# A prologue that streams tile by tile, with the first scores inside it and the normalised tokens transposed by the DMA

**Trace summary.** The page is one execution under the profiler, slowest core; times in us unless marked ns, Lnnn a source line. Parts: engine busy times, 40 slices in busy tenths (PEclk is TensorE's granted clock), DMA queues, the critical chain, the costliest instruction groups (busy, mean ns, idle before and its releaser), DMA issues.

```text
span 837.9 us, 9306 instructions; the slowest of 8 cores (836.1 to 837.9 us)
## 1 busy us (share of the span) xinstructions
PE 754.7 (90%) x3840; PEld 353.4 (42%) x3840; DVE 258.6 (31%) x292; ACT 146.3 (17%) x212; POOL 12.7 (2%) x25
## 2 busy tenths in 40 slices
PE   0045999999999999999999999999999999999997
PEld 0034444444444444444444444444444444444443
DVE  4478112002002011115411551155114511451146
ACT  1876620210310300110011001100110011001100
POOL 6000000000000000000000000000000000000000
PEclk9975899999999999999999999999999999999999
DMA  8999999996000065824500340035003410000027
GB/s 227 244 107 102 119 108 104 121 101 77 1 1 1 1 88 76 103 36 74 71 8 1 66 74 12 1 67 73 12 1 61 71 20 1 0 2 0 1 109 293
DMA packets 82888, 55.16 MB, mean 66 GB/s; under 512 B 78160, under 2 KB 78160, under 8 KB 82272
## 3 DMA queue, kind: packets, MB, share of 16 engines
q0 software_dynamic: 2976, 27.30, 23.9%
q1 hardware_dynamic: 79872, 27.28, 17.2%
HBM read 46.17 MB, written 27.26 MB: 88 GB/s over the span
## 4 chain that ended last, share of the span: by engine, by line
PE 87%; DVE 4%; issue 3%; ACT 3%; DMA 2%; POOL 0%; DVEq 0%; ACTq 0%; POOLq 0%
PE ps L269 13%; PE ps L310 10%; PE ps L331 10%; PE ps L312 10%; PE ps L329 10%; PE ps L345 10%; PE ps L348 10%; PE ps L295 7%; PE ps L297 7%; DMA x_sb<-x 2%; ACT ps L435 1%; DVE scr L535 1%; DVE arena L546 1%; ACT scr L490 1%; DVE arena L541 1%
## 5 line engine op out<-in xcount | busy, mean ns | idle before, releaser
L345 PE MATMUL ps<-arena 128*128 128x512 bf16 x384 | 145.5, 379 | 8.5 <-ACT scr L490 4.3
L310 PE MATMUL ps<-xnT,arena 128*128 128x512 bf16 x384 | 145.5, 379 | 1.8 <-DVE x_sb L571 1.8
L329 PE MATMUL ps<-xnT,arena 128*128 128x512 bf16 x384 | 145.5, 379 | 0.0
L331 PE MATMUL ps<-xnT,arena 128*128 128x512 bf16 x384 | 145.5, 379 | 0.0
L312 PE MATMUL ps<-xnT,arena 128*128 128x512 bf16 x384 | 145.5, 379 | 0.0
L622 DVE TENSOR_TENSOR arena<-scr,ps 128x1024 bf16<-128x1024 f32 x48 | 58.6, 1221 | 281.5 <-ACT scr L490 281.5
L348 PE MATMUL ps<-arena 128*128 128x512 bf16 x384 | 145.5, 379 | 0.0
L629 DVE SCALAR_TENSOR_TENSOR x_sb<-ps,x_sb 128x1024 f32<-128x1024 f32 x96 | 117.6, 1225 | 50.7 <-PE ps L348 50.6
L490 ACT ACTIVATE scr<-ps 128x1024 f32<-128x1024 f32 x48 | 49.2, 1024 | 421.1 <-PE ps L331 421.1
L269 PE MATMUL ps<-arena,xnT 128*128 128x512 bf16 x512 | 113.3, 384 | 0.0
L295 PE MATMUL ps<-arena 128*128 128x512 bf16 x256 | 96.3, 376 | 5.7 <-ACT arena L421 4.5
(11 more groups left out here) (46 smaller groups left out, 311.3 us busy)
## 6 DMA issues: line engine op xcount, KB each, us to landing
x_sb<-x POOLq DMA_DIRECT2D x8, 1024.0 KB, 17.4
o<-x_sb SPq DMA_DIRECT2D x16, 512.0 KB, 2.8
wg_bf<-wg POOLq DMA_DIRECT2D x4, 1536.0 KB, 81.8
wu_bf<-wu POOLq DMA_DIRECT2D x4, 1536.0 KB, 95.6
wd_bf<-wd POOLq DMA_DIRECT2D x4, 1536.0 KB, 174.0
arena<-wg_bf SPq DMA_TRANSPOSE x48, 3.8
arena<-wu_bf SPq DMA_TRANSPOSE x48, 3.8
arena<-wd_bf SPq DMA_TRANSPOSE x24, 5.2
```

Of the source, the lines that this page charges most:

```text
L310: te.matmul(base[:, 0:512], lg, xnT_sl(dc, th * 1024, 512), start=st_, stop=sp_)
L329: te.matmul(base[:, 1024:1536], lu, xnT_sl(dc, th * 1024, 512), start=st_, stop=sp_)
L331: ins = te.matmul(base[:, 1536:2048], lu, xnT_sl(dc, th * 1024 + 512, 512), start=st_, stop=sp_)
L345: te.matmul(ps03[:, q5 * 1024: q5 * 1024 + 512], lh, wdT_sl(b2, hcb * 1024, 512), start=st_, stop=sp_)
```

**Starting point.**

| | before |
|---|---|
| median of 3 executions | 839.57 us (839.34 to 950.69) |
| profiled execution | 839.4 us, span of the slowest core 837.9 us (all cores 836.1 to 837.9) |
| busy: TensorE / VectorE / ScalarE | 754.7 / 258.6 / 146.3 us |
| TensorE busy from 0 to 20, 20 to 40, 40 to 60, 60 to 80 us | 0.0, 1.0, 6.8, 12.0 us |
| granted TensorE clock in the same stretches | 1.00, 1.00, 0.84, 0.50 |
| granted clock from 90 to 100 us, from 100 us to the end | 0.95, 1.00 |
| moved by DMA from 0 to 20, 20 to 40, 40 to 60 us | 222, 252, 113 GB/s |
| transposing DMAs of the weights, issue to landing, median | 3.8 us (512x128, 96 of them), 5.2 us (1024x128, 24) |
| TensorE's waits from 80 us on, by releaser | 4.5 + 1.2 us before the token products, 4.3 + 4.1 us before down, 1.8 us before gate, 2.7 us before xn's transposes |

**Computes.**

```python
# x: (8, 2048, 1024) f32; w_gate, w_up: (3072, 1024) i32; w_down: (1024, 3072) i32
xn = (x - mean(x)) / sqrt(var(x) + 1e-5)              # over the last axis
# attention
logp = log_softmax(xn); p = exp(logp)
neg_ent = sum(p * logp, -1)
cross = einsum('bid,bjd->bij', p, logp)
attn = softmax(-(neg_ent[:, :, None] - cross), -1)
att = einsum('bij,bjd->bid', attn, xn)
# feed-forward, weights scaled by 1/127
h = silu(xn @ wg.T) * (xn @ wu.T)
out = x + att + h @ wd.T
```

**Patch.**

- VectorE takes all statistics, one tile per step: statistics of tile k, p of tile k-1, normalisation of tile k straight to bf16, evacuation of p's transpose of tile k-1. ScalarE's exponential reads x itself, with scale and bias.
- The normalised tokens are transposed by one DMA per tile on SyncE's queue, SBUF to SBUF, and no longer by TensorE and ScalarE.
- 32 of the 64 scores are issued inside the prologue, from step 4 on, as tiles come in; 24 of them before the last transpose of p. The other two groups of queries are scored behind the first and second products.
- x comes on GpSimd's queue in 16 loads of one tile (before: 8 of two).
- The weights are laid out by block on the host, and GpSimd's queue casts them from HBM straight into SBUF, once a block's buffer is free. The copies in HBM and the transposing weight loads are gone.
- The product with the tokens uses three matmuls of 342, 342 and 341 columns, with the denominator as a column of ones beside the tokens. The feed-forward rotates over the PSUM banks with another order of waits.

```diff
...
 H = 3072
 NT = T // 128
 NDC = D // 128
-NHC = H // 128
 HBLK = 4
-NBLK = NHC // HBLK
+NBLK = H // 128 // HBLK
+NPASS = HBLK * 2
 NSG = 4
-NPAIR = NT // 2
+XT = D + 2
...
-PRE = 12
+UNITS_AT = {
+    4: [(0, 0), (1, 0)], 5: [(2, 0), (3, 0)],
+    6: [(4, 0), (5, 0)], 7: [(6, 0), (7, 0)],
+    8: [(0, 1), (8, 0)], 9: [(1, 1), (9, 0)],
+    10: [(2, 1), (10, 0)], 11: [(3, 1), (11, 0)],
+    12: [(4, 1), (12, 0)], 13: [(5, 1), (13, 0)],
+    14: [(6, 1), (14, 0)], 15: [(7, 1), (15, 0)],
+    16: [(j, 1) for j in range(8, 16)],
+}
+UNITS = [u for k in sorted(UNITS_AT) for u in UNITS_AT[k]]
+NEARLY = len(UNITS)
+UNITS += [(j, i) for i in (2, 3) for j in range(NT)]
+UNIT_NO = {u: n for n, u in enumerate(UNITS)}
...
     x_hbm = nc.dram_tensor("x", [T, D], F32, kind="ExternalInput").ap()
-    wg_hbm = nc.dram_tensor("wg", [H, D], I32, kind="ExternalInput").ap()
-    wu_hbm = nc.dram_tensor("wu", [H, D], I32, kind="ExternalInput").ap()
-    wd_hbm = nc.dram_tensor("wd", [D, H], I32, kind="ExternalInput").ap()
+    wg_hbm = nc.dram_tensor("wg", [NBLK * 128, NDC * 512], I32,
+                            kind="ExternalInput").ap()
+    wu_hbm = nc.dram_tensor("wu", [NBLK * 128, NDC * 512], I32,
+                            kind="ExternalInput").ap()
...
-    wg_bf = nc.dram_tensor("wg_bf", [H, D], BF16, kind="Internal").ap()
-    wu_bf = nc.dram_tensor("wu_bf", [H, D], BF16, kind="Internal").ap()
-    wd_bf = nc.dram_tensor("wd_bf", [D, H], BF16, kind="Internal").ap()
...
-        scr32 = sb("scr32", [128, 4096], F32)
+        pT_gu = sb("pT_gu", [128, NDC * T], BF16)
+        ex_hd = sb("ex_hd", [128, 2 * NT * 512], BF16)
+        xntok = sb("xntok", [128, NT * XT], BF16)
+        scr = sb("scr", [128, 2 * D], F32)
         ptile = sb("ptile", [128, 2 * D], BF16)
         sb_id = sb("sb_id", [128, 128], BF16)
...
+        def att_bank(ii):
+            return 2 + 3 * (ii % 2)
+        def score_bank(n):
+            return (0, 1, 6, 7)[n % 4] if n < NEARLY else n % 2
+        def score_before(n):
+            return n - 4 if n < NEARLY + 2 else n - 2
+        def tr_p_bank(t):
+            return (4 + t % 2) * 1024
...
-        def last_ps03_pass(b):
...
-        @block.gpsimd
...
-                g.dma_start(
-                    out=x_sb[:, q * 2 * D:(q + 1) * 2 * D].rearrange(
-                        "p (t d) -> p t d", t=2),
-                    in_=x_r[:, q * 2:(q + 1) * 2, :]).then_inc(s_x[q], 16)
-            for r in range(0, H, 768):
-                g.dma_start(out=wg_bf[r:r + 768, :],
-                            in_=wg_hbm[r:r + 768, :]).then_inc(s_cast, 16)
-                g.dma_start(out=wu_bf[r:r + 768, :],
-                            in_=wu_hbm[r:r + 768, :]).then_inc(s_cast, 16)
-            for r in range(0, D, 256):
-                g.dma_start(out=wd_bf[r:r + 256, :],
-                            in_=wd_hbm[r:r + 256, :]).then_inc(s_cast, 16)
         @block.sync
         def _(sy):
...
-                h0 = b * 512
...
-                for dc in range(NDC):
-                    sy.dma_start(
-                        out=wgT_sl(b2, dc * 512, 512),
-                        in_=wg_bf[h0:h0 + 512, dc * 128:(dc + 1) * 128],
-                        transpose=True).then_inc(s_gu[b2], 16)
-                    sy.dma_start(
-                        out=wuT_sl(b2, dc * 512, 512),
-                        in_=wu_bf[h0:h0 + 512, dc * 128:(dc + 1) * 128],
-                        transpose=True).then_inc(s_gu[b2], 16)
...
-                    sy.wait_ge(s_att, NT)
-                else:
-                    sy.wait_ge(s_m5, (b - 1) * NT)
-                for hcb in range(HBLK):
-                    sy.dma_start(
-                        out=wdT_sl(b2, hcb * 1024, 1024),
-                        in_=wd_bf[:, h0 + hcb * 128: h0 + (hcb + 1) * 128],
-                        transpose=True).then_inc(s_wd[b2], 16)
+            for t in range(NT):
+                sy.wait_ge(s_xnc, t + 1)
+                sy.dma_start(
+                    out=dc_view(xnT[:, :], t), in_=xtok_sl(t, 0, D),
+                    transpose=True).then_inc(s_xnTd[t], 16)
             for tt in range(NT):
                 sy.wait_ge(s_acc, (NBLK - 1) * NT + tt + 1)
                 sy.dma_start(out=o_r[:, tt, :], in_=xs(tt)).then_inc(s_out, 16)
             sy.wait_ge(s_out, NT * 16)
+        @block.gpsimd
+        def _(g):
+            g.dma_start(out=xs(0), in_=x_r[:, 0, :]).then_inc(s_x[0], 16)
+            g.dma_start(out=sb_id[:, :], in_=id_hbm[:, :]).then_inc(s_id, 16)
+            for t in range(1, NT):
+                g.dma_start(out=xs(t), in_=x_r[:, t, :]).then_inc(s_x[t], 16)
+            for b in range(NBLK):
+                o = (b % 2) * 8192
+                rows = slice(b * 128, (b + 1) * 128)
+                if b < 2:
+                    g.wait_ge(s_m1, len(UNITS))
+                else:
+                    g.wait_ge(s_m3, (b - 1) * NPASS)
+                g.dma_start(out=pT_gu[:, o:o + 4096],
+                            in_=wg_hbm[rows, :]).then_inc(s_gu[b % 2], 16)
+                g.dma_start(out=pT_gu[:, o + 4096:o + 8192],
+                            in_=wu_hbm[rows, :]).then_inc(s_gu[b % 2], 16)
+                if b < 2:
+                    g.wait_ge(s_att, NT)
+                else:
+                    g.wait_ge(s_m5, (b - 1) * NT)
+                o = HBLK * T + (b % 2) * HBLK * D
+                g.dma_start(out=ex_hd[:, o:o + HBLK * D],
+                            in_=wd_hbm[rows, :]).then_inc(s_wd[b % 2], 16)
...
-            def transp_xn(t):
-                q = t % 2
-                if t == 0:
-                    te.wait_ge(s_id, 16)
-                te.wait_ge(s_xnc, t + 1)
-                if t >= 2:
-                    te.wait_ge(s_xnTe, t - 1)
-                for dc in range(NDC):
-                    ins = te.transpose(
-                        ps_bf[:, q * 1024 + dc * 128:q * 1024 + dc * 128 + 128],
-                        xntok_sl(t, dc * 128, 128), sb_id[:, :])
-                ins.then_inc(s_xnTr, 1)
             def transp_p(t):
...
                 te.wait_ge(s_pc, t + 1)
                 if t >= 2:
                     te.wait_ge(s_pTe, t - 1)
                 for dc in range(NDC):
-                    ins = te.transpose(
-                        ps_bf[:, 2048 + q * 1024 + dc * 128:
...
+                    o = tr_p_bank(t) + dc * 128
+                    ins = te.transpose(ps_bf[:, o:o + 128],
+                                       p_sl(t, dc * 128, 128), sb_id[:, :])
                 ins.then_inc(s_pTr, 1)
...
+            def score(n):
+                j, i = UNITS[n]
+                te.wait_ge(s_xnTd[j], 16)
+                te.wait_ge(s_pTe, 4 * i + 4)
+                if score_before(n) >= 0:
+                    te.wait_ge(s_m1e, score_before(n) + 1)
+                for dc in range(NDC):
+                    ins = te.matmul(bank(score_bank(n)),
+                                    xnT_sl(dc, j * 128, 128),
+                                    pT_sl(dc, i * 512, 512),
+                                    start=(dc == 0), stop=(dc == NDC - 1))
                 ins.then_inc(s_m1, 1)
...
-                    if ii == 0:
...
-                    for jc in range(NT):
-                        lhsT = sc_sl(jc, isub * 128, 128)
-                        st_ = (jc == 0)
-                        sp_ = (jc == NT - 1)
-                        te.matmul(attA, lhsT, xntok_sl(jc, 0, 512),
-                                  start=st_, stop=sp_)
-                        te.matmul(attB, lhsT, xntok_sl(jc, 512, 512),
-                                  start=st_, stop=sp_)
-                        ins = te.matmul(den, lhsT, ones_bf[:, :],
-                                        start=st_, stop=sp_)
-                    ins.then_inc(s_att, 1)
...
+            def attend(ii):
+                sg, isub = ii // 4, ii % 4
+                bk = att_bank(ii)
+                te.wait_ge(s_m1e, 1 + max(UNIT_NO[j, sg] for j in range(NT)))
+                if ii >= 2:
+                    te.wait_ge(s_ate, ii - 1)
...
+                for j in range(NT):
+                    lhsT = ex_sl(sg, j, isub * 128, 128)
+                    st_, sp_ = j == 0, j == NT - 1
+                    te.matmul(bank(bk, C3), lhsT, xtok_sl(j, 0, C3),
+                              start=st_, stop=sp_)
+                    te.matmul(bank(bk + 1, C3), lhsT, xtok_sl(j, C3, C3),
+                              start=st_, stop=sp_)
+                    ins = te.matmul(bank(bk + 2, C3 - 1), lhsT,
+                                    xtok_sl(j, 2 * C3, C3 - 1),
+                                    start=st_, stop=sp_)
+                ins.then_inc(s_att, 1)
+            def gate_up(b, ps_no):
+                idx = b * NPASS + ps_no
+                hcb, th = ps_no // 2, ps_no % 2
+                if ps_no == 0:
...
+                if ps_no >= 2:
                     te.wait_ge(s_hact, idx - 1)
```

(322 more changed lines are left out.)

266 lines of the change are left out of this document (57 added, 209 removed).

**Effect.** Change in run time: -6.6%.

| | before | after |
|---|---|---|
| median | 840.11 us | 784.2 us |
| ratio to before, 95% interval | | 0.9336 (0.9314 to 0.9357) |
| span of the profiled slowest core | 837.9 us | 781.0 us |
| TensorE busy, share of the span | 754.7 us, 90% | 738.2 us, 95% |
| clock granted from 60 to 80 us | 0.50 | 0.98, then 0.85 |

The kernel is 6.6% faster. One of the four executions after took 884.73 us with one die at a lower clock, and the ratio leaves it out.

What follows compares the result with a forecast made beforehand. The prediction took TensorE to bound the feed-forward and VectorE to pace the prologue. Early scores 113, remaining scores 55, token products 112, feed-forward 498, waits 2 and end 5 summed to 785 us, range 768 to 808.

Steps and rivals of the forecast that it cites:

- Early scores end near 113 us: Prologue: start 6 us, seven steps 39, nine steps 96, last p 3, eight scores 14 put the early scores' end near 113.
- seven steps of 4.7 us and nine of 6.3: Prologue: seven steps at VectorE's pace make 39 us; nine with scores and transposes, partly at half clock, make 96.
- the way in which the kernel could end slower: Prologue: transposes beside loads of x land after 20 us or more, steps take 13, total about 870; slower had 0.02.
- 5.2 us for a landing: Prologue, from step 7 on: each score needs its own tile's DMA transpose, taken to land in 5.2 us.
- The chain that it named: Prologue, from step 7: landing 5.2, score 1.73, p's transpose 0.5, VectorE about 4.3 span two steps, about 6 us each.
- the half clock for part of the steps: Prologue: TensorE some 65% busy may get clock 0.50, where two scores and a transpose take 8 us; average step 6.3.
- Remaining scores 55: After the prologue: 32 scores at 27.66 us per 16 take 55 us.
- token products 112: Attention: 1,025 columns at 216 ns per 512 make 27.9 us a group with overhead, 112 us in all.
- feed-forward 498: Feed-forward: 2,304 matmuls of 216 ns on TensorE make 498 us.
- end 5: End of the kernel: the last evacuation and store cost 5 us.
- Waits between stages: 16 us shrink to 2: Between stages: TensorE waits of 16 us in all shrink to about 2.

**Why the prediction was right, and which of its steps were off.**

The prediction gave 785 us, a range of 768 to 808, and 0.95 for faster by over 2%. The kernel took 784.2 us against 840.1, ratio 0.9336 (0.9314 to 0.9357). That 785 and 784.2 lie less than 1 us apart is partly luck. The terms of the prediction's sum measured 110.8 + 55.3 + 112.8 + 497.3 + 0 + 4.8 = 781.0 us, the span of the slowest core, 4 us under the 785; the time of this execution is 783.8 us, 2.8 us more than its span, and for that the sum had no term.

**Main cause.** The largest single part of the gain, about half, comes from scores that TensorE computes while tiles are still being prepared. With all 32 early scores put behind the prologue and nothing else changed the kernel took 811.3 us, 27 us more. By the traces the whole prologue is worth 36.6 of the 56.9 us between the spans: the first token product starts at 110.8 us with 32 scores done, where it started at 119.8 us with 16 done. Without the early scores it started at 138.9 us with 32 done, so 28.1 us of the 36.6 are theirs. The other 8.5 us go with the rest of the new prologue (one tile per step, fewer passes over x, one load per tile); which of these gives them wasn't tried apart. Behind the prologue, TensorE's gaps give 16.0 us and the new split of the token product 4.6 us by the traces.

**Early scores end near 113 us: measured 110.8, by two misses that nearly cancel.** A step is the work on one tile of the prologue. The prediction took seven steps of 4.7 us and nine of 6.3.
- It missed a stall at the start. The first transposing DMAs of the normalised tokens were issued at 10.2 and 13.4 us, while the last of the 16 loads of x was being issued or just had been, and most were still under way, and the second landed only after 21.9 us. TensorE waited for them twice, VectorE stood still for 8.0 us behind TensorE, and statistics of tile 7 started at 44.4 us, not at 39. The prediction named this mechanism only as the way in which the kernel could end slower, with a landing of 20 us in every step; its own sum had nothing for it. With the loads of x paced three tiles ahead the first score waited for no landing, but later transposes met later loads, waits for landings grew from 9.0 to 16.2 us, and the kernel took 789.7 us. So loads under way delay the transposes. The Trainium skill, "DMA: Bandwidth & Descriptors", section "Issuing engines are not separate DMA queues", says that transfers started by different engines run on the same 16 DMA engines and interleave; the trace agrees: landings took up to 21.9 us beside the loads and 3.0 to 4.0 us, 3.1 in the median, from 43 us on without them.
- It put the later steps too high: the nine took about 49 us and not 57. It took 5.2 us for a landing, from transposes of as many elements (1024x128 bf16) out of HBM, and the clock partly at half. Landings were 3.0 to 4.0 us, and a step took 5.6 us on average (statistics of tiles 8 and 15 start at 48.5 and 87.8 us). The chain that it named is there: landing, score, p's transpose, then VectorE, over two steps. With a landing of 3.1 us it makes (3.1 + 1.73 + 0.5 + 4.3) / 2 = 4.8 us, and five of these seven steps average 4.85. The other two took 7.5 us, with a wait that the prediction didn't have: TensorE waited 2.1 and 2.0 us for ScalarE's exponentials and then ran eight matmuls in 2.8 to 3.0 us. With each score moved two tiles behind, so that none needs its own tile's transpose, both waits went, steps fell to 4.14 us and the kernel took 778.4 us.

**The clock.** The prediction expected the half clock for part of the steps, since the kernel before had shown 0.50 at 60% busy from 60 to 80 us. After, the stretches of ten microseconds from 50 to 100 us show 0.83, 0.98, 0.85, 1.00 and 1.00. Eight matmuls of 512 columns took 1.73 us, the 2.4 GHz level, and 2.8 to 3.5 us in the spells that lay partly or wholly at the 1.2 GHz level; one such spell follows a wait of 2.1 us at 51.7 us. The size was overstated. To read the clock from the busy time was unsafe as well: with the weight casts held back in the kernel before, TensorE was 57% busy in the same 20 us at a granted 0.99. What the spells cost shows between the cores, though nothing here sets it apart: in this execution the two cores with the highest mean granted clock (0.999 and 0.998) ended at 774.8 and 774.1 us, and the four at 0.992 or 0.993 at 778.7 to 781.0 us.

**Remaining scores 55, token products 112, feed-forward 498, end 5.** Measured: two times 27.63, four times 28.2, 776.15 minus 278.86 = 497.3, and 4.8 us. In the token product three matmuls of 342, 342 and 341 columns replace 512, 512 and 1: with the old split put back a group took 29.5 us again, not 28.2, and the kernel 788.3 us, 4 us more. The Trainium skill, "TensorE: Matmul & The Clock Gate", section "Wait — 56ns, not 53.3ns?", gives N / 2.4 GHz plus about 2.5 ns from one matmul to the next, and no less than about 25 ns however small N is. An estimate from that page is 64 times 435 ns = 27.8 us for the new split and 64 times 457 ns = 29.2 us for the old, and the measured 28.2 and 29.4 to 29.5 us lie 0.2 to 0.4 us above it.

**Waits between stages: 16 us shrink to 2.** Measured: none from 120 us on. Of the 57 us the gaps in attention gave 6.3 and those in the feed-forward 9.7. This is read from the two traces, and no run undid it: that the new bank orders and waits close the gaps, and which of them closes which, is not shown.

**What didn't carry the gain.** The transposes by DMA: with xn's transposes back on TensorE and ScalarE the kernel took 787.4 us, so they are worth 3 us; TensorE then waited 13.3 us for ScalarE's copies, and no longer for landings. The removed weight casts: with these held back until the prologue's end in the kernel before, it took 839.7 us, ratio 1.0003 (0.9993 to 1.0013). That run frees only the prologue. The direct weight loads in the feed-forward weren't tried apart; TensorE waited for no weight load in either trace.

**What to carry to other kernels.**

When the bound engine idles in a prologue, find the work that needs only finished tiles and issue it there; the price is the step that this work forces on the preparing engine, here 5.6 us on average where it was 4.55 without early scores. In an in-order queue don't let a consumer need the tile that was made a moment ago: two tiles of distance took the step from 5.6 to 4.1 us. A small DMA beside bulk loads should be costed at the landing seen under load. Spreading the bulk loads only spread the collision here, and the kernel took 5.5 us more.

**What was not expected of the hardware.**

- A transposing DMA of 128x1024 bf16, SBUF to SBUF, landed in 3.1 us on quiet DMA engines and in up to 21.9 us beside queued loads of 512 KB. With fewer loads queued, but more spread, the longest was 10.1 us.
- The record of the granted clock and the rate of the matmuls can disagree for some microseconds. From 30 to 34 us of the kernel after the record shows 1.00, while the eight matmuls that began at 29.15 us took 3.30 us, the rate of the 1.2 GHz level. With x paced, sixteen took 6.44 us from 28.57 us on at a recorded 1.00.
- A matmul of one column is not free: matmuls of 512, 512 and 1 column took 0.460 us per key tile, and the same 1,025 columns split evenly in three took 0.441, which makes 1.3 us per group of 64.
